# First head group's q and k copies cut into two column halves, each started after its half of the projection

## The chip, the cores and the metric

The kernel runs on one core of one Trainium2 chip. The metric is the device time of one execution in microseconds (us). A core has TensorE (PE, matmuls and transposes into PSUM), VectorE (DVE), ScalarE (ACT), GpSimd (POOL) and SyncE (SP); SP and POOL issue the DMAs here, each on a queue of its own, and 16 DMA engines move the bytes of both.

## What is computed

Two layers, each with a residual and a layer norm, on x of shape (8, 1024, 256): a graph layer with a dense weighted adjacency, then masked attention with 8 heads of 32.

```
x = layernorm(x + (adj @ x) @ W0 + b0)
q, k, v = x @ Wq + bq, x @ Wk + bk, x @ Wv + bv        # 8 heads of 32
scores = q @ k^T / sqrt(32) + (1 - adj) * -1e9
x = layernorm(x + softmax(scores) @ v @ Wo + bo)
```

## The kernel before, in words

The first layer takes the first 250 us. Then `layer_norm_2` runs the attention of one batch element after the other, eight in all. The heads are worked in two groups of four (`HG` = 4). A batch has a front and 64 steps. One step is one head and one tile of 128 queries: PE computes the scores of 128 queries against 1024 keys (L1040, two matmuls of 512 columns), DVE adds the mask and takes the extreme (L874), ACT exponentiates (L796), PE transposes the result (L1065, two sets of four), ACT and DVE copy it out of PSUM (L782, L789, L887), and PE multiplies by the values (L1086). Steps run in the order query tile, then head, so the first four steps need heads 0, 1, 2 and 3 in this order, and step 2 also needs the exponentials of step 0.

Matrices are kept as two terms, a high part and the rest (`split_terms`), so a product is three matmuls. The scores do this in one: `q_parts` holds for every head three strips of 32 partitions (high, low, high) and `k_parts` (high, high, low), 96 partitions contracted at once. A front makes them. `project_qk` (L1000) computes eight units `f` for a batch: `qk_unit` gives group, half of the columns and q or k, so units 0 to 3 are the first group in the order q first half, k first half, q second half, k second half, and units 4 to 7 the second group. ACT writes the high part (`qk_high`, L748) and DVE the low part (`qk_low`, L840, which counts up `qk_lo_ready`) into a staging tile; for the first group it is a part of `probsT` that is free then. From there DMAs within SBUF, three for each head and each of q and k, place the strips: `place_head`, L623, each 32 partitions by 1024 columns of 4 bytes, 128 KB. For the first group SP issues those of q (12), after unit 2, and POOL those of k (12), after unit 3; both go head by head. For the second group SP issues all 24.

PE's order around this is written out by hand: projection units 0 to 3, the value projections (L1009), units 4 and 5, score of step 0, unit 6, score of step 1, unit 7, score of step 2, transposes of step 0, score of step 3, and so on. PE waits ahead of the first score of each head for the head's copies (`wait_placed`), which are counted in `parts_placed` (SP) and `placed_by_pool` (POOL). Behind the copies SP's queue holds the store of the previous batch's result (`result`, which waits for POOL's normalization, L728) and the copies of the second group; behind POOL's copies stands that normalization.

Of the kernel before, what the change touches and what calls it, by code (L numbers as in the profile page):

```python
# [19 lines left out]
F32 = mybir.dt.float32  # L20
# [5 lines left out]
BANK = 512  # L26
# [13 lines left out]
def build(nc, x, adj, weights, biases, out):  # L40
# [11 lines left out]
    with ExitStack() as whole:  # L52
# [3 lines left out]
        def sem(ctx, name):  # L56
# [24 lines left out]
        layer_norm_1(nc, sb, sem, x, adj, weights, biases, x1_dram, shared,  # L81
                     (B, N, D, NT, DC, HALVES, TPH, GROUPS, SCALE))
        layer_norm_2(nc, sb, sem, x1_dram, out, shared, (B, N, D, NT, DC, HALVES, TPH, HD, HG, GROUPS))


# [373 lines left out]
def layer_norm_2(nc, sb, sem, x1_dram, out, shared, sizes):  # L459
    B, N, D, NT, DC, HALVES, TPH, HD, HG, GROUPS = sizes  # L460
# [3 lines left out]
    QF = GROUPS * 2 * HALVES  # L464
# [3 lines left out]
    PARTS = 3  # L468
# [12 lines left out]
    with ExitStack() as ctx:  # L481
# [34 lines left out]
        qk_lo_ready = sem(ctx, "qk_lo_ready")  # L516
        parts_placed = [sem(ctx, f"parts_placed{i}") for i in range(HEADS)]
        placed_by_pool = [sem(ctx, f"placed_by_pool{i}") for i in range(HEADS)]
# [24 lines left out]
        passed = sem(ctx, "passed2")  # L543

        def rows(dram, b):
            return dram[b].rearrange("(t p) d -> p t d", p=P)

        def staged(g, which):

            if g == 0:  # L550
                return probsT[:, 1, 2 * which * N:2 * (which + 1) * N].rearrange("p (w n) -> p w n", w=2)
            return x1[:].rearrange("p (w t) d -> p w (t d)", w=2) if which else q1_staged[:]
# [41 lines left out]
        def outputT(g, t):  # L594

            if t == NT - 1:
                return o_last_hi[:, g], o_last_lo[:, g]
            return fT_hi[:, g, t * P:(t + 1) * P], fT_lo[:, g, t * P:(t + 1) * P]
# [8 lines left out]
        late_low = {0: (QF - 3,), 1: (QF - 2, QF - 1)}  # L607


        pool_copies = [(hh, 1) for hh in range(HG)]  # L610

        def wait_placed(engine, head, batches):

            by_pool = sum(PARTS for hd, which in pool_copies if hd == head)
            for semaphore, copies in ((parts_placed[head], 2 * PARTS - by_pool), (placed_by_pool[head], by_pool)):
                if copies:
                    engine.wait_ge(semaphore, 16 * copies * batches)

        def place_head(queue, g, hh, which):

            parts, order = ((q_parts, (0, 1, 0)), (k_parts, (0, 0, 1)))[which]
            for r, part in enumerate(order):
                queue.dma_start(parts[r * HD:(r + 1) * HD, HG * g + hh, :].bitcast(F32),  # L623
                                staged(g, which)[hh * HD:(hh + 1) * HD, part, :]) \
                     .then_inc((placed_by_pool if g == 0 and (hh, which) in pool_copies else parts_placed)
                               [HG * g + hh], 16)

        def at(b, per, n):  # L630

            assert n > 0
            return b * per + n
# [2 lines left out]

        @block.sync
        def _(sp):
            def place(b, g):

                for hh in range(HG):
                    for which in range(2):
                        if g == 0 and (hh, which) in pool_copies:
                            continue
                        if hh == 0:
                            sp.wait_ge(qk_lo_ready, at(b, QF, 4 * g + 3 + which))
                        place_head(sp, g, hh, which)

            def load_x1(b):

                for head in range(HG, HEADS):
                    wait_placed(sp, head, b)
                sp.dma_start(x1[:], rows(x1_dram, b)).then_inc(x1_loaded, 16)

            def residual(b):
                sp.dma_start(h[:], rows(x1_dram, b)).then_inc(res_loaded, 16)

            def result(b):
                sp.wait_ge(normed, b + 1)
                sp.dma_start(rows(out, b), h[:]).then_inc(stored, 16)  # L660

            def batch(b, last):

                place(b + 1, 0)
                result(b)
                place(b + 1, 1)
                sp.wait_ge(stored, 16 * b + 16)
                residual(b + 1)
                if not last:
                    load_x1(b + 2)  # L670

            sp.wait_ge(x1_stored, 16 * B)
            residual(0)
            place(0, 0)
            place(0, 1)
            load_x1(1)
            for b in range(B - 2):
                batch(b, False)
            batch(B - 2, True)
            sp.wait_ge(normed, B)  # L680
            sp.dma_start(rows(out, B - 1)[:, 0:POOL_SHARE], h[:, 0:POOL_SHARE]).then_inc(stored, 16)
            sp.wait_ge(normed_by_dve, 1)
            sp.dma_start(rows(out, B - 1)[:, POOL_SHARE:NT], h[:, POOL_SHARE:NT]).then_inc(stored, 16)
            sp.wait_ge(stored, 16 * (B + 1))

        @block.gpsimd
        def _(pool):
            pool.memset(ones[:], 1.0).then_inc(ones_ready, 1)
            pool.wait_ge(ones_ready, 1)

            def place(b):

                pool.wait_ge(qk_lo_ready, at(b, QF, 4))
                pool.sem_inc(passed, 1)
                for hh, which in pool_copies:
                    place_head(pool, 0, hh, which)

            def batch(b, last):
                def widen(s):
                    pool.wait_ge(recip_ready, at(b, SETS, s + 1))  # L700
                    if s >= 1:
                        pool.wait_ge(recip_turned, at(b, SETS, s))
                    pool.tensor_tensor(recip_wide[:], recip[:, s, :].rearrange("p (h a) -> p h a", a=1)  # L703
                                       .broadcast_to([P, HG, HD]),
                                       ones[:].rearrange("p (a d) -> p a d", a=1).broadcast_to([P, HG, HD]),
                                       ALU.mult).then_inc(wide_ready, 1)

                def o_low(s):
                    high, low = outputT(s // NT, s % NT)
                    pool.wait_ge(o_ready, at(b, SETS, s + 1))  # L710
                    pool.tensor_tensor(low, o_full[:], high.bitcast(F32), ALU.subtract) \  # L711
                        .then_inc(o_lo_ready, 1)

                for s in range(SETS + 1):
                    if s < SETS:
                        widen(s)
                    if s >= 1:
                        o_low(s - 1)
                    if s == 2:
                        pool.wait_ge(res_loaded, 16 * b + 16)  # L720
                        pool.tensor_tensor(h[:], h[:], b_rows[:, 1:2, :].broadcast_to([P, NT, D]), ALU.add) \
                            .then_inc(res_ready, 1)
                if not last:
                    place(b + 1)
                pool.wait_ge(shift_ready, b + 1)
                pool.sem_inc(passed, 1)
                for t in range(POOL_SHARE if last else NT):
                    ins = pool.tensor_scalar(h[:, t, :], h[:, t, :], rstd[:, t:t + 1], shift[:, t:t + 1],  # L728
                                             ALU.mult, ALU.add)
                ins.then_inc(normed, 1)  # L730

            place(0)
            for b in range(B - 1):
                batch(b, False)
            batch(B - 1, True)

        @block.scalar
        def _(act):
# [32 lines left out]
            def attention(b, last):  # L771
                def take_even(i):

                    s, hh = divmod(i, HG)
                    if hh == 0:
                        if s >= 2:
                            act.wait_ge(av_done, at(b, SETS, s - 1))
                        if s == 1:
                            for head in range(HG):
                                wait_placed(act, head, b + 1)  # L780
                    act.wait_ge(turned, at(b, 2 * STEPS, 2 * i + 1))
                    act.activation(probsT_of(s)[:, hh, 0:TPH, :].rearrange("p k q -> p (k q)"),  # L782
                                   psum[:, ring_bank("even", i), :], ACT.Copy).then_inc(act_taken, 1)
# [378 lines left out]
```

## Time and profile before

| | us |
|---|---|
| median of 3 runs | 1533.12 (1531.53 to 1534.48) |
| the profiled execution | 1535.31 |
| its span, first to last instruction | 1533.5 |
| PE busy with matmuls | 1466.3 (96%) |
| DVE busy | 1164.4 (76%) |
| ACT busy | 1094.1 (71%) |
| POOL busy | 307.4 (20%) |
| mean granted TensorE clock | 0.980 |

A row of a timeline gives the start and the duration in us, engine, line, operation, the tile written and those read, the count, and in brackets the idle time of the engine ahead of it with what ended it. Matmuls overlap: the next one starts before the modelled end of the one before. A busy share near 100% therefore does not say that PE runs at its peak, and PE's clock, in tenths of full speed or as a fraction, says how fast a busy PE works. A row of stretches gives, for each engine, the busy time and the number of instructions, then the granted clock, the mean busy share of the 16 DMA engines and what they moved.

### The profile page before, as it was taken

What the parts mean: (1) busy time and instruction counts of PE and PEld (TensorE: products, weight loads), DVE (VectorE), ACT (ScalarE), POOL (GpSimd) and SP (SyncE); (2) the same over time, 40 slices, a digit from 0 to 9 for tenths busy, and PEclk for the clock granted to TensorE, in tenths of its full rate; (3) what the DMA queues carried; (4) which work ended last, traced back from release to release, by engine and by line L of the source; (5) the groups of instructions that cost most, each with busy time, mean ns of one, the idle gap of its engine ahead of it and who ended that gap; (6) DMA issues with size and microseconds to landing.
All of it is one profiled execution on the core that took longest, in us unless ns stands there. A gap on an engine that the chain in (4) does not pass through costs nothing.

```text
span 1533.5 us, 39894 instructions
## 1 busy us (share of the span) xinstructions
PE 1466.3 (96%) x15936; PEld 1234.6 (81%) x15936; DVE 1164.4 (76%) x2420; ACT 1094.1 (71%) x2002; POOL 307.4 (20%) x453
## 2 busy tenths in 40 slices
PE   7999997999999999999999989998999999999995
PEld 6888886788878887888788878887888788887884
DVE  5544345788778887888688868886888688878885
ACT  4221211799779976998599859985998689868985
POOL 5232420110022112211221022113201311132101
PEclk9999999999999999999999999999999999999998
DMA  6112223700081007200730063004500360026000
GB/s 209 56 55 86 79 82 102 173 2 2 2 206 44 2 3 185 65 2 2 164 85 2 2 144 106 2 2 116 134 2 2 78 172 2 2 58 164 1 3 28
DMA packets 64672, 100.65 MB, mean 66 GB/s; under 512 B 7536, under 2 KB 50160, under 8 KB 64496
## 3 DMA queue, kind: packets, MB, share of 16 engines
q1 hardware_dynamic: 59888, 85.61, 20.7%
q0 software_dynamic: 4608, 12.59, 3.9%
q8 instruction: 123, 2.02, 0.6%
q14 instruction: 53, 0.43, 0.1%
HBM read 31.07 MB, written 16.78 MB: 31 GB/s over the span
## 4 chain that ended last, share of the span: by engine, by line
PE 70%; SPq 5%; DMA 3%; DVE 3%; ACT 2%; issue 1%; POOL 0%; DVEq 0%
PE psum L1065 29%; PE psum L1040 18%; PE psum L1086 17%; SPq L623 5%; DMA q_parts<-probsT 3%; PE psum L1009 2%; PE psum L1000 2%; PE psum L977 1%; PE psum L1072 1%; DVE probsT L840 1%; DVE psum L874 1%; DVE stats L852 1%; DVE probsT L887 1%; ACT probs L796 0%; ACT probsT L748 0%
## 5 line engine op out<-in xcount | busy, mean ns | idle before, releaser
L874 DVE CUSTOM_DVE_ANT_0 psum<-psum,mask 128x1024 f32<-128x1024 f32 x512 | 628.9, 1228 | 141.8 <-issue 114.1
L796 ACT ACTIVATE probs<-psum,far 128x1024 f32<-128x1024 f32 x512 | 572.2, 1118 | 64.0 <-DVE far L874 54.3
L1065 PE MATMUL psum<-ident,probs 128*128 128x128 f32 x4096 | 544.8, 276 | 0.5
L1065 PEld LDWEIGHTS psum<-ident,probs 128*128 128x128 f32 x4096 | 483.9, 143 | 71.9 <-issue 25.0
L1040 PE MATMUL psum<-k_parts,q_parts 96*128 96x512 f32 x1024 | 374.3, 447 | 28.9 <-DMA q_parts<-probsT 23.1
L782 ACT ACTIVATE probsT<-psum 128x512 f32<-128x512 f32 x512 | 304.6, 595 | 53.7 <-PE psum L1065 51.1
L1086 PE MATMUL psum<-probsT,v 128*32 128x128 f32 x8192 | 276.7, 276 | 3.1 <-ACT probsT L789 3.1
L887 DVE COPY probsT<-psum 128x512 f32<-128x512 f32 x384 | 260.1, 677 | 3.3 <-PE psum L1065 3.3
L1086 PEld LDWEIGHTS psum<-probsT,v 128*32 128x32 f32 x8192 | 208.2, 109 | 45.8 <-issue 44.5
L1040 PEld LDWEIGHTS psum<-k_parts,q_parts 96*128 96x128 f32 x1024 | 157.4, 193 | 87.4 <-issue 55.4
L703 POOL TENSOR_TENSOR recip_wide<-recip,ones 128x128 f32<-128x128 f32 x128 | 51.1, 399 | 678.7 <-DVE recip L892 678.6
L410 PE MATMUL psum<-adjT_hi,x_hi 128*128 128x512 f32 x256 | 100.9, 394 | 3.5 <-POOL x_lo L206 3.5
L297 DVE TENSOR_TENSOR fT_lo<-psum,fT_hi 128x512 fp32r<-128x512 f32 x32 | 22.1, 690 | 106.5 <-ACT fT_hi L244 106.5
L244 ACT ACTIVATE fT_hi<-psum 128x512 fp32r<-128x512 f32 x32 | 19.1, 598 | 117.3 <-PE psum L410 117.3
L796 ACT ACTIVATION_READ_ACCUMULATOR probs<-psum,far 128x1 f32 x512 | 101.9, 199 | 0.0
L410 PE MATMUL psum<-adjT_hi,x_lo 128*128 128x512 f32 x256 | 99.9, 390 | 0.0
L410 PE MATMUL psum<-adjT_lo,x_hi 128*128 128x512 f32 x256 | 99.7, 389 | 0.0
L711 POOL TENSOR_TENSOR fT_lo<-o_full,fT_hi 128x128 fp32r<-128x128 f32 x112 | 51.0, 456 | 238.2 <-DVE fT_hi L901 238.2
L789 ACT ACTIVATE probsT<-psum 128x512 f32<-128x512 f32 x128 | 75.9, 593 | 0.0
L874 DVE DVE_READ_ACCUMULATOR2_ANT far<- 128x1 f32 x512 | 72.6, 142 | 0.0
L1009 PE MATMUL psum<-w_hi,fT_hi 128*128 128x256 f32 x240 | 71.9, 300 | 0.0
L1009 PE MATMUL psum<-w_hi,fT_lo 128*128 128x256 f32 x240 | 66.6, 277 | 0.0
(90 smaller groups left out, 1601.0 us busy)
## 6 DMA issues: line engine op xcount, KB each, us to landing
q_parts<-probsT SPq DMA_DIRECT2D x96, 128.0 KB, 4.4
k_parts<-probsT POOLq DMA_DIRECT2D x96, 128.0 KB, 5.8
q_parts<-q_staged SPq DMA_DIRECT2D x96, 128.0 KB, 2.8
k_parts<-x SPq DMA_DIRECT2D x96, 128.0 KB, 2.7
xin<-in_x SPq DMA_DIRECT2D x8, 1024.0 KB, 6.4
x_rows<-h SPq DMA_DIRECT2D x8, 1024.0 KB, 8.4
x<-x_rows SPq DMA_DIRECT2D x8, 1024.0 KB, 7.4
h<-x_rows SPq DMA_DIRECT2D x8, 1024.0 KB, 5.9
```

Of the source, the lines that this page charges most:

```text
L410: ins = pe.matmul(psum[:, c, :], lhsT, rhs, start=(mt == 0 and n == 0), stop=(mt == NT - 1 and n == 2))
L623: queue.dma_start(parts[r * HD:(r + 1) * HD, HG * g + hh, :].bitcast(F32), staged(g, which)[hh * HD:(hh + 1) * HD, part, :]) \
L703: pool.tensor_tensor(recip_wide[:], recip[:, s, :].rearrange("p (h a) -> p h a", a=1) .broadcast_to([P, HG, HD]), ones[:].rearrange("p (a ...
L782: act.activation(probsT_of(s)[:, hh, 0:TPH, :].rearrange("p k q -> p (k q)"), psum[:, ring_bank("even", i), :], ACT.Copy).then_inc(act_tak ...
L789: act.activation(probsT_of(s)[:, hh, TPH:NT, :].rearrange("p k q -> p (k q)"), psum[:, ring_bank("odd", i), :], ACT.Copy).then_inc(act_tak ...
L796: act.activation(probs[:, i % 2], slot(i), ACT.Exp, bias=far[:, i:i + 1], scale=-1.0, accum_out=sums[:, i // HG, i % HG:i % HG + 1]).then_ ...
L874: dve.tensor_tensor_reduce(slot(i), slot(i), mask[:, i // HG % NT, :], 1.0, FAR, ALU.add, ALU.min, far[:, i:i + 1]).then_inc(masked, 1)
L887: dve.tensor_copy(probsT_of(s)[:, hh, TPH:NT, :].rearrange("p k q -> p (k q)"), psum[:, ring_bank("odd", i), :]).then_inc(dve_taken, 1)
L1009: ins = pe.matmul(psum[:, bank, slot_cols], lhsT, rhs, start=(dc == 0 and n == 0), stop=(dc == DC - 1 and n == 2))
L1040: ins = pe.matmul(psum[:, 2 * (i % 2) + half, :], q_parts[0:PARTS * HD, head, qt * P:(qt + 1) * P], k_parts[0:PARTS * HD, head, half * BAN ...
L1065: ins = pe.transpose(psum[:, ring_bank(kind, i), t * P:(t + 1) * P], probs[:, i % 2, kt * P:(kt + 1) * P], ident[:])
L1086: ins = pe.matmul(psum[hh * HD:(hh + 1) * HD, O_BANK, 0:P], v[:, kt, head * HD:(head + 1) * HD], probsT_of(s)[:, hh, kt, :], start=(kt == ...
```

## The change

Each copy of the first head group is cut into two of 512 columns (32 partitions, 64 KB). On both queues the copies of all four heads' first half come first, and the copies of the second half follow. SP waits for the low part of unit 0 ahead of its first half and of unit 2 ahead of its second; POOL for unit 1 and unit 3. The counts that `wait_placed` waits for follow from that. The copies of the second group stay as they are, on SP.

```diff
@@ -607,25 +607,28 @@
         late_low = {0: (QF - 3,), 1: (QF - 2, QF - 1)}
 
 
-        pool_copies = [(hh, 1) for hh in range(HG)]
-
         def wait_placed(engine, head, batches):
 
-            by_pool = sum(PARTS for hd, which in pool_copies if hd == head)
-            for semaphore, copies in ((parts_placed[head], 2 * PARTS - by_pool), (placed_by_pool[head], by_pool)):
-                if copies:
-                    engine.wait_ge(semaphore, 16 * copies * batches)
-
-        def place_head(queue, g, hh, which):
+            if head < HG:
+                engine.wait_ge(parts_placed[head], 16 * HALVES * PARTS * batches)
+                engine.wait_ge(placed_by_pool[head], 16 * HALVES * PARTS * batches)
+            else:
+                engine.wait_ge(parts_placed[head], 16 * 2 * PARTS * batches)
+
+        def place_rows(queue, placed, g, hh, which, cols):
 
             parts, order = ((q_parts, (0, 1, 0)), (k_parts, (0, 0, 1)))[which]
             for r, part in enumerate(order):
-                queue.dma_start(parts[r * HD:(r + 1) * HD, HG * g + hh, :].bitcast(F32),
-                                staged(g, which)[hh * HD:(hh + 1) * HD, part, :]) \
-                     .then_inc((placed_by_pool if g == 0 and (hh, which) in pool_copies else parts_placed)
-                               [HG * g + hh], 16)
-
-
+                queue.dma_start(parts[r * HD:(r + 1) * HD, HG * g + hh, cols].bitcast(F32),
+                                staged(g, which)[hh * HD:(hh + 1) * HD, part, cols]) \
+                     .then_inc(placed[HG * g + hh], 16)
+
+        def place_first(queue, placed, b, which):
+
+            for half in range(HALVES):
+                queue.wait_ge(qk_lo_ready, at(b, QF, 2 * half + which + 1))
+                for hh in range(HG):
+                    place_rows(queue, placed, 0, hh, which, slice(half * BANK, (half + 1) * BANK))
 
         def at(b, per, n):
 
@@ -636,15 +639,13 @@
 
         @block.sync
         def _(sp):
-            def place(b, g):
+            def place_second(b):
 
                 for hh in range(HG):
                     for which in range(2):
-                        if g == 0 and (hh, which) in pool_copies:
-                            continue
                         if hh == 0:
-                            sp.wait_ge(qk_lo_ready, at(b, QF, 4 * g + 3 + which))
-                        place_head(sp, g, hh, which)
+                            sp.wait_ge(qk_lo_ready, at(b, QF, 4 + 3 + which))
+                        place_rows(sp, parts_placed, 1, hh, which, slice(0, N))
 
             def load_x1(b):
 
@@ -661,9 +662,9 @@
 
             def batch(b, last):
 
-                place(b + 1, 0)
+                place_first(sp, parts_placed, b + 1, 0)
                 result(b)
-                place(b + 1, 1)
+                place_second(b + 1)
                 sp.wait_ge(stored, 16 * b + 16)
                 residual(b + 1)
                 if not last:
@@ -671,8 +672,8 @@
 
             sp.wait_ge(x1_stored, 16 * B)
             residual(0)
-            place(0, 0)
-            place(0, 1)
+            place_first(sp, parts_placed, 0, 0)
+            place_second(0)
             load_x1(1)
             for b in range(B - 2):
                 batch(b, False)
@@ -687,13 +688,6 @@
         def _(pool):
             pool.memset(ones[:], 1.0).then_inc(ones_ready, 1)
             pool.wait_ge(ones_ready, 1)
-
-            def place(b):
-
-                pool.wait_ge(qk_lo_ready, at(b, QF, 4))
-                pool.sem_inc(passed, 1)
-                for hh, which in pool_copies:
-                    place_head(pool, 0, hh, which)
 
             def batch(b, last):
                 def widen(s):
@@ -721,7 +715,7 @@
                         pool.tensor_tensor(h[:], h[:], b_rows[:, 1:2, :].broadcast_to([P, NT, D]), ALU.add) \
                             .then_inc(res_ready, 1)
                 if not last:
-                    place(b + 1)
+                    place_first(pool, placed_by_pool, b + 1, 1)
                 pool.wait_ge(shift_ready, b + 1)
                 pool.sem_inc(passed, 1)
                 for t in range(POOL_SHARE if last else NT):
@@ -729,7 +723,7 @@
                                              ALU.mult, ALU.add)
                 ins.then_inc(normed, 1)
 
-            place(0)
+            place_first(pool, placed_by_pool, 0, 1)
             for b in range(B - 1):
                 batch(b, False)
             batch(B - 1, True)
```

## Rows read from the trace of the kernel before

**Rows 1.** List of PE's waits (who waited for whom: us in total, times, longest).

```profile
PE psum L1040 <- DMA q_parts<-probsT: 23.1, 10, 3.4
```

**Rows 2.** Timeline of PE, one front: start, duration (us), work, [idle before it].

```profile
744.78 0.39 PE L1000 MATMUL psum<-fT_hi,w_lo 128*128 128x512 f32 x1
745.01 0.40 PE L1000 MATMUL psum<-fT_lo,w_hi 128*128 128x512 f32 x1
745.44 0.70 PE L1040 MATMUL psum<-k_parts,q_parts 96*128 96x512 f32 x2
...
752.57 0.97 PE L1040 MATMUL psum<-k_parts,q_parts 96*128 96x512 f32 x2 [2.43 <-DMA q_parts<-probsT]
753.34 1.91 PE L1065 MATMUL psum<-ident,probs 128*128 128x128 f32 x8
...
757.43 1.04 PE L1065 MATMUL psum<-ident,probs 128*128 128x128 f32 x8
...
760.60 0.73 PE L1040 MATMUL psum<-k_parts,q_parts 96*128 96x512 f32 x2
```

**Rows 3.** Timeline of PE, the next front.

```profile
902.08 0.40 PE L1000 MATMUL psum<-fT_lo,w_hi 128*128 128x512 f32 x1
...
910.22 1.22 PE L1040 MATMUL psum<-k_parts,q_parts 96*128 96x512 f32 x2 [3.37 <-DMA q_parts<-probsT]
...
919.32 0.73 PE L1040 MATMUL psum<-k_parts,q_parts 96*128 96x512 f32 x2 [0.24 <-ACT probs L796]
```

**Rows 4.** Stretches: length, busy us of each engine, granted PE clock, DMA share, GB/s.

```profile
752.89:756.30 3.41, 3.41 (x14) 2.88 (x13) 2.01 (x4) 1.55 (x2) 0.00 (x0) 0.50 1.01 305
909.90:916.73 6.83, 6.51 (x24) 5.63 (x25) 3.97 (x6) 3.32 (x5) 0.00 (x0) 0.50 0.99 276
```

**Rows 5.** Stretches with the DMA engines' share and GB/s, same columns.

```profile
737.30:738.40 1.10, 1.10 (x12) 1.10 (x11) 0.93 (x9) 1.08 (x2) 0.00 (x0) 1.00 0.00 0
738.40:740.90 2.50, 2.50 (x24) 2.50 (x23) 1.80 (x5) 2.46 (x4) 1.59 (x4) 1.00 0.96 210
742.50:751.40 8.90, 7.07 (x30) 4.92 (x28) 5.73 (x9) 4.38 (x7) 6.96 (x14) 1.00 1.00 215
...
0.00:20.00 20.00, 11.80 (x52) 10.64 (x53) 5.53 (x8) 8.47 (x12) 8.29 (x11) 1.00 0.94 326
```

**Rows 6.** DMA queues (packets, MB, share), 742.50 to 751.40, then 739.35 to 740.95.

```profile
q0 software_dynamic: 498, 1.34, 71.3%
q1 hardware_dynamic: 208, 0.57, 28.8%
...
q1 hardware_dynamic: 112, 0.32, 92.0%
```

**Rows 7.** Timeline of SP's DMA issues, same front.

```profile
737.27 1.15 SPq L623 DMA_DIRECT2D q_parts<-probsT  x2
...
742.47 2.12 SPq L623 DMA_DIRECT2D q_parts<-probsT  x1
...
749.33 2.05 SPq L623 DMA_DIRECT2D q_parts<-probsT  x1
```

**Rows 8.** Timeline of POOL, same front.

```profile
739.31 5.86 POOL L623 DMA_DIRECT2D k_parts<-probsT  x12 [8.25 <-DVE probsT L840]
...
759.43 0.40 POOL L703 TENSOR_TENSOR recip_wide<-recip,ones 128x128 f32<-128x128 f32 x1 [9.92 <-DVE recip L892]
```

**Rows 9.** Timeline of VectorE (DVE), low parts of the first group's four units.

```profile
733.02 0.75 DVE L840 SCALAR_TENSOR_TENSOR probsT<-psum,b_cols,probsT 128x512 fp32r<-128x512 f32 x1 [0.62 <-ACT probsT L748]
734.40 0.75 DVE L840 SCALAR_TENSOR_TENSOR probsT<-psum,b_cols,probsT 128x512 fp32r<-128x512 f32 x1 [0.63 <-ACT probsT L748]
...
736.49 0.75 DVE L840 SCALAR_TENSOR_TENSOR probsT<-psum,b_cols,probsT 128x512 fp32r<-128x512 f32 x1
...
737.96 0.75 DVE L840 SCALAR_TENSOR_TENSOR probsT<-psum,b_cols,probsT 128x512 fp32r<-128x512 f32 x1 [0.17 <-ACT probsT L748]
```

## The prediction

> **What bounds the kernel now.** The page comes first: TensorE (PE) is the busiest engine by far, so time comes back only where PE is held up or slowed. The list of waits shows where that is: in the attention part the longest named wait of PE is for the copies that lay out q, 23.1 us in ten places [rows 1]. PE's timeline over the front of one batch, the stretch between its last projections and its first steps, shows the place [rows 2]. There are eight such fronts, one for each batch, and they repeat; from score step 6 on the batches take the same time as each other, so what the change is worth is read from the last projection ahead of score 0 to score 6.
>
> PE is ready for score 0 when its last projection matmul has run, at 745.01 + 0.23 (the pitch of these matmuls) = 745.24, and starts it at 745.44. Between score 0 and score 2 lie two projection units and score 1; then PE is idle for 2.43 us until score 2 at 752.57, which waits for the third head of q [rows 2]. Each of the scores 0 to 3 needs another head, so all four heads of the group are wanted within four steps. After the idle the granted clock is 0.50, the lower of the two levels (1.2 against 2.4 GHz), for 3.41 us; in another front, after 3.37 us idle, it is 0.50 for 6.83 us [rows 3, 4]. At that level two score matmuls take 1.22 us instead of 0.70 and eight transposes 1.91 instead of 1.04 [rows 2, 3]. Four of the eight fronts are of the first kind and four of the second. From PE's readiness to score 6 they take 760.60 - 745.24 = 15.36 us [rows 2] and 919.32 - (902.08 + 0.23) = 17.01 us [rows 3], 16.2 on the mean.
>
> **What the copies are bound by.** A head needs three copies for q (SP) and three for k (POOL), each 32 partitions by 1024 columns, 128 KB. Between 742.50 and 751.40 the DMA engines' busy share is 1.00 at 215 GB/s [rows 5]; POOL's queue moves 1.34 MB of that and SP's 0.57 MB, so 150 and 64 GB/s [rows 6]. SP issues two copies in 1.15 us while nothing is in its way (0.6 each), but in that stretch each takes some 2.1 us (four of them, from 742.47 to 751.38) [rows 7]. So the stretch is bound by bytes, not by issues, and SP has the smaller part. The forecast rests on this.
>
> The page "SBUF — State Buffer" of the Trainium skill, section "Door 1: The DMA port swizzle", says that the partition alone picks one of 16 ports and that 32 neighbouring partitions reach 8 of them; half of its 435 GB/s would be 218, and this trace agrees with 215 [rows 5]. By that rule a cut along the columns frees no port and the rate stays.
>
> **The change, part by part.**
> *Triggers.* SP now begins when the third of the four projection units has its low part (736.49 + 0.75 = 737.24; first issue 737.27), POOL after the fourth (737.96 + 0.75 = 738.71; first issue 739.31) [rows 7 to 9]. After the change SP begins after the first unit, at 733.02 + 0.75 + 0.03 = 733.80, and POOL after the second, at 734.40 + 0.75 + 0.60 = 735.75 [rows 9]. That is 3.5 us earlier on both queues. Behind these waits stand, on SP, the result and the copies of the second group, and on POOL the normalization, and all of these come later than the waits end.
>
> *Issues.* Twelve copies of 128 KB on each queue become 24 of 64 KB. Issuing alone takes SP 24 x 0.6 = 14.4 us instead of 7.2, and POOL 24 x 0.49 = 11.8 us instead of 5.86 [rows 7, 8]. POOL is then busy with issues until 747.5 instead of 745.17, and its normalization ends 2.3 us later. SP comes to the result only after its last copy, now after 751.38 [rows 7], and POOL itself has 9.92 us of idle ahead of its next work at 759.43 [rows 8], so this costs nothing; without that cover it would be 2.3 us a batch.
>
> *Order.* The loop has the half outside and the head inside. Head 0 is complete with the 15th copy of each queue, where it was the third; heads 1 to 3 with the 18th, 21st and 24th. So the first score waits behind the first halves of heads 1 to 3, which nobody wants yet.
>
> *When head 0 is there.* SP's bytes start 1.1 us after its first issue (share 0.00 up to 738.40 for an issue at 737.27 [rows 5, 7]), so at 734.9, and POOL's 1.6 us after its own (SP's queue alone moves anything until 740.95, for an issue at 739.31 [rows 6, 8]), so at 737.4. Up to there SP has moved 2.5 / 0.6 = 4.2 copies. The other 10.8 x 65.5 KB = 707 KB go beside POOL. POOL hands in 65.5 KB each 0.49 us, 134 GB/s; if it gets all of that, SP has 215 - 134 = 81 GB/s and is done after 8.7 us, at 746.1. If SP's rate stays as now, 64 GB/s, it needs 11.0 us and is done at 748.4. The same reckoning for head 2 of now (SP's ninth copy: 2.5 us at 210 GB/s are 4.0 copies up to 740.9 [rows 5], then 5 x 131 KB at 64 GB/s) gives 751.1, and it came at 752.5 [rows 2], 1.4 us later: a copy lands with its slowest engine. So the ends are 746.1 and 748.4 + 1.4 = 749.8. I take 748.5, the value at SP's measured rate, because POOL's 134 is near its 150 and the two corrections pull opposite ways.
>
> *What PE does with it.* It is ready at 745.24 and waits 748.5 - 745.24 = 3.26 us ahead of score 0, where it waited 0.2. This idle is as long as the one in [rows 3], so the granted clock falls, now under two scores and two projection units rather than under transposes. These sixteen matmuls take 16 x 0.23 = 3.7 us at full clock. In [rows 3, 4] the low level lasted until 916.73, 6.5 us past the end of the idle; in that time 3.25 us of the work gets done, and with the rest the 3.7 become 7.0 us. Heads 1 to 3 land in that time (three more copies of 0.8 to 1.0 us each) and hold nothing up. From score 2 to score 6 it was 760.60 - 752.57 = 8.03 us with one slow set of transposes in it; less 1.91 - 1.04 = 0.87 that is 7.2 at full clock [rows 2]. Sum: 3.26 + 7.0 + 7.2 = 17.5 us a front against 16.2 now, +1.3 us, times eight, +10 us. What is won at scores 2 and 3 is paid at score 0.
>
> **The rivals.**
> *A, copies at the issue pace.* If half copies were not held by bytes, head 0 would land at about 733.8 + 15 x 0.6 + 1.1 = 743.9, ahead of PE. Then 3.7 + 7.2 = 10.9 us a front, -5.3 x 8 = -42 us: 1491. For it: 326 GB/s in the first 20 us [rows 5], where the mask is loaded in pieces of 2 KB, but those go to 128 partitions. Against it: share 1.00 at 215 GB/s with 32 partitions.
> *B, SP gets all that POOL leaves.* Head 0 at 746.1 to 746.5: some 1.1 us of waiting, and a clock that stays up or falls for the short time: 1.1 + 3.7 + 7.2 = 12.0, or 13.7 with a low stretch of 3.41 us (1.7 us of work lost). -4.2 to -2.5 us a front, 1499 to 1513. This is the case on the other side, and what decides is whether head 0 lands before about 747: then the 3.5 us of earlier start outweigh the detour behind the other heads.
> *C, the forecast's wait with the short low stretch.* 3.26 + 3.7 + 1.7 + 7.2 = 15.9, -0.3 x 8: 1531, no change. For it: half of the fronts now have the short one.
> *D, a copy of 64 KB costs as much as one of 128 KB.* Then 30 - 4.2 copies at 107 GB/s take 15.8 us from 737.4, head 0 lands at 753, the wait is 8 us: +6 x 8 = +48, 1581. No row speaks for it; against it speak the 326 GB/s of small pieces. The page "DMA: Bandwidth & Descriptors" of the Trainium skill, section "Rules for kernel authors", advises to coalesce and calls transfers under 64 KB mostly overhead; it stands behind D, and no run here shows it.
>
> **How the numbers follow.** The profiled execution took 1535.31 us with a span of 1533.5, against a median of 1533.12; the sum is a difference within the span, so it is put on the median: 1533.1 + 10 = 1543. Chances: forecast 0.53, A 0.08, B 0.18, C 0.14, D 0.07. The forecast's own ends are head 0 at 747.4 (+1 us) and at 749.8 (+21 us), 1534 to 1554. The range of 8 in 10 runs from 1510, inside B, to 1560; it leaves out A, most of B's lower part, and D. About 0.2% (3 us) can be told from no change. Slower by more: the forecast but for its low edge, and D, 0.60. Within: C and that edge, less the part of C that wins a little, 0.12. Faster: A, B and that part, 0.28.
>
> **What would show it.** Right: the first copies are issued 3.5 us earlier; PE's longest idle of a front moves from ahead of score 2 to ahead of score 0 and is 2 to 4.5 us; the granted clock is 0.50 under the two projection units between the scores; the DMA share is near 1.00 at about 215 GB/s with SP's queue at 64 to 81; from PE's readiness to score 6 it takes some 17.5 us. Wrong: score 0 within 1 us of readiness (B or A), or a rate over 260 GB/s while both queues copy (A), or near 107 (D).

## The result

The changed kernel takes 1514.9 us (median of 4 runs, 1514.63 to 1516.76) against 1533.8 of the kernel before on the same chip: a ratio of 0.9873, 95% interval 0.986 to 0.9886. That is faster by 1.3% where 0.7% slower was forecast. Its profiled execution took 1514.68 us with a span of 1512.9.

The same front as in [rows 2], now on PE's timeline (start, duration, work, idle ahead of it):

```profile
738.18 0.40 PE L994 MATMUL psum<-fT_lo,w_hi 128*128 128x512 f32 x1
740.51 0.73 PE L1034 MATMUL psum<-k_parts,q_parts 96*128 96x512 f32 x2 [1.94 <-DMA q_parts<-probsT]
...
742.47 0.62 PE L1034 MATMUL psum<-k_parts,q_parts 96*128 96x512 f32 x2
...
744.60 0.70 PE L1034 MATMUL psum<-k_parts,q_parts 96*128 96x512 f32 x2
...
746.44 0.70 PE L1034 MATMUL psum<-k_parts,q_parts 96*128 96x512 f32 x2 [0.27 <-ACT probs L790]
...
751.96 0.74 PE L1034 MATMUL psum<-k_parts,q_parts 96*128 96x512 f32 x2
```

PE is ready at 738.18 + 0.23 = 738.41, starts score 0 at 740.51 after 1.94 us of listed idle, score 2 at 744.60 and score 6 at 751.96: 13.55 us from readiness to score 6, against 15.36 [rows 2] and 17.01 [rows 3]. Over all eight fronts the mean is 13.6 against 16.1, and 2.5 x 8 = 20 us is the whole difference of the spans (20.6). The rest of a batch takes the same time in both.

The listed wait of PE for q's copies is less than half of [rows 1]; the second row is the stretch from readiness to score 6, the third the stretch in which both queues copy, and the last two are that stretch's queues (columns as in [rows 4] and [rows 6]):

```profile
PE psum L1034 <- DMA q_parts<-probsT: 10.8, 10, 2.3
...
738.40:751.96 13.56, 10.62 (x58) 7.99 (x57) 10.79 (x19) 9.38 (x17) 6.76 (x14) 1.00 0.78 212
729.90:741.80 11.90, 9.96 (x69) 8.82 (x68) 5.90 (x18) 5.14 (x7) 11.86 (x25) 1.00 0.88 222
...
q0 software_dynamic: 752, 1.52, 49.4%
q1 hardware_dynamic: 808, 1.12, 38.1%
```

The granted clock is 1.00 through the whole front, where [rows 4] had 0.50 for 3.41 or 6.83 us after each idle. And while both queues copy, POOL moves 1.52 MB and SP 1.12 MB in 11.90 us, 128 and 94 GB/s, where [rows 6] had 150 and 64.

The issues of the front (SP, POOL) and the result behind them answer [rows 7, 8]:

```profile
726.98 16.55 SPq L622 DMA_DIRECT2D q_parts<-probsT  x24
744.83 0.39 SPq L661 DMA_DIRECT2D out<-h  x1
...
728.62 11.81 POOL L622 DMA_DIRECT2D k_parts<-probsT  x24 [4.39 <-DVE probsT L834]
740.47 4.33 POOL L722 TENSOR_SCALAR h<-h,rstd,shift 128x256 f32<-128x256 f32 x8
750.79 0.40 POOL L697 TENSOR_TENSOR recip_wide<-recip,ones 128x128 f32<-128x128 f32 x1 [5.99 <-DVE recip L886]
```

SP's 24 copies take 16.55 us, 0.69 each, with no issue as long as the 2.1 us of [rows 7]; POOL's take 11.81.

### The profile page after: what moved, and what is told of

Read it like the earlier page. It is cut to its first block, busy times and chain, and to the rows that moved or that the text cites. A ratio compares the mean times of both kernels' runs of the same rounds, so it can differ in the third digit from the quotient of the medians.

```text
span 1512.9 us, 40079 instructions
## 1 busy us (share of the span) xinstructions
PE 1453.9 (96%) x15936; PEld 1221.8 (81%) x15936; DVE 1160.8 (77%) x2420; ACT 1092.9 (72%) x2002; POOL 355.8 (24%) x549
## 4 chain that ended last, share of the span: by engine, by line
PE 69%; SPq 5%; ACT 3%; DVE 2%; DMA 2%; issue 1%; POOL 0%; DVEq 0%; POOLq 0%
PE psum L1059 27%; PE psum L1034 19%; PE psum L1080 17%; SPq L622 5%; PE psum L1003 2%; PE psum L994 2%; DMA q_parts<-probsT 2%; ACT probs L790 2%; PE psum L971 1%; PE psum L1066 1%; DVE psum L868 1%; DVE probsT L881 1%; DVE probsT L834 0%; ACT probsT L742 0%; ACT probsT L783 0%
## 5 line engine op out<-in xcount | busy, mean ns | idle before, releaser
L1059 PE MATMUL psum<-ident,probs 128*128 128x128 f32 x4096 | 533.0, 272 | 0.5
L1059 PEld LDWEIGHTS psum<-ident,probs 128*128 128x128 f32 x4096 | 472.8, 140 | 68.7 <-issue 21.2
L1034 PE MATMUL psum<-k_parts,q_parts 96*128 96x512 f32 x1024 | 365.9, 438 | 21.9 <-DMA q_parts<-probsT 10.8
L1034 PEld LDWEIGHTS psum<-k_parts,q_parts 96*128 96x128 f32 x1024 | 154.1, 189 | 83.7 <-issue 55.4
L622 POOL DMA_DIRECT2D k_parts<-probsT x192 | 94.6, 501 | 42.2 <-DVE probsT L834 39.7
```

The source lines that it names most:

```text
L622: queue.dma_start(parts[r * HD:(r + 1) * HD, HG * g + hh, cols].bitcast(F32), staged(g, which)[hh * HD:(hh + 1) * HD, part, cols]) \
L1034: ins = pe.matmul(psum[:, 2 * (i % 2) + half, :], q_parts[0:PARTS * HD, head, qt * P:(qt + 1) * P], k_parts[0:PARTS * HD, head, half * BAN ...
L1059: ins = pe.transpose(psum[:, ring_bank(kind, i), t * P:(t + 1) * P], probs[:, i % 2, kt * P:(kt + 1) * P], ident[:])
```

## The experiments

All ten were timed beside the kernel before; the rates, waits and clocks of the table are worked out from their traces. Rates are GB/s while POOL's copies of a front move (median of the fronts but the first); "score 0" is the wait from PE's readiness, "to score 6" the time from readiness to score 6 (means of eight fronts, us); "low clock" the time at a granted clock of 0.50 in the eight fronts. The rates are medians, so a sum can be off by one.

| kernel | POOL + SP = rate | score 0 | to score 6 | low clock | ratio to before (95%) |
|---|---|---|---|---|---|
| before | 147 + 63 = 210 | 0.2 | 16.1 | 41 | 1 |
| changed | 130 + 91 = 222 | 1.6 | 13.6 | 3 | 0.9873 (0.986 to 0.9886) |
| e1 cut alone, late | 125 + 79 = 203 | 0.0 | 17.9 | 51 | 1.0115 (1.0084 to 1.0146) |
| e2 halves outside, late | 130 + 93 = 224 | 4.7 | 18.3 | 48 | 1.0143 (1.0116 to 1.017) |
| e3 filler in the kernel before | 149 + 62 = 210 | 0.2 | 15.0 | 3 | 0.9949 (0.9933 to 0.9964) |
| e4 pairs of heads | 120 + 79 = 200 | 0.0 | 14.1 | 20 | 0.9903 (0.9872 to 0.9934) |
| e5 triples | 127 + 88 = 215 | 0.1 | 12.3 | 7 | 0.9829 (0.9806 to 0.9852) |
| e6 triples, head 3 whole | 133 + 83 = 217 | 0.2 | 11.8 | 0 | 0.9776 (0.9759 to 0.9792) |
| e7 cut, late, POOL at other heads | 134 + 101 = 235 | 5.0 | 18.6 | 51 | 1.0131 (1.0114 to 1.0147) |
| e8 POOL cut alone, late | 129 + 97 = 225 | 0.6 | 13.8 | 3 | 1.0027 (1.0004 to 1.005) |
| e9 POOL's part of the change | 115 + 110 = 225 | 2.0 | 14.1 | 10 | 0.988 (0.9854 to 0.9906) |
| e10 SP's part of the change | 193 + 56 = 250 | 4.0 | 17.8 | 48 | 1.0098 (1.0071 to 1.0126) |

**The changed kernel without its early start, head by head (e1) and with the halves outside (e2).** In `place_first`:

```diff
-            for half in range(HALVES):
-                queue.wait_ge(qk_lo_ready, at(b, QF, 2 * half + which + 1))
-                for hh in range(HG):
+            queue.wait_ge(qk_lo_ready, at(b, QF, 3 + which))
+            for hh in range(HG):                  # e1; e2 has the two loops the other way round
+                for half in range(HALVES):
```

> The cut alone: the copies of the first group are cut as in the change, but both halves start when they start now (SP after unit 2, POOL after unit 3) and go head by head, so no head waits behind another's first half. Theory 'pace': in the kernel before, POOL puts 12 copies of 128 KB into its queue within 6 us, twice as fast as they can be moved, and its backlog takes the DMA engines from SP; cut copies come in at half that pace (about 130 GB/s), so SP gets what is left, 80 to 90 GB/s instead of 64. Then head 2 of q lands about 1 to 2 us earlier than now, PE's idle ahead of score 2 shrinks from 2.4 to 3.4 us to 1 to 2 us, and the time is 1518 to 1526. Rival 'early start': the gain of the change comes from the 3.5 us of earlier start alone; then this kernel is at 1533 or slower, since it issues twice as many copies.

> As the change, half outside and head inside, but with the late start of the kernel before on both queues. Both theories: the copies land as in the changed kernel, 3.5 to 3.9 us later, so head 0 is there about 16.5 us after the low part of unit 0 (12.1 to 13.6 in the changed kernel), PE waits some 5 us ahead of score 0, the granted clock falls under the projections, and the time is 1550 to 1560. If the order were harmless, the time would be that of the cut head by head, within 3 us.

e1 is slower than the kernel before, 1.0115. SP's part rises from 63 to 79 GB/s, as "pace" had it, but head 2 comes no sooner (20 us after unit 0's low part in most fronts, 18.8 before). The rate of both together falls to 203, and SP loses its lead: ahead of POOL's first bytes, e1's front shows SP alone at the pace of its issues,

```profile
743.76:745.60 1.84, 1.84 (x18) 1.84 (x17) 1.12 (x3) 1.81 (x3) 1.27 (x3) 1.00 0.46 107
```

107 GB/s at a DMA share of 0.46, where whole copies had 210 at 0.96 [rows 5]. The theory was right on the share and wrong on the time, which is the rival's (1533 or slower). e2, with the order of the change, waits 4.7 us ahead of score 0 and drops the clock, which is the forecast's picture; against the changed kernel it shows what 3.5 us of earlier start are worth in this order, 1.0143 against 0.9873, or some 40 us. Its rate is 224: the order of halves and heads alone raises the rate over that of e1.

**A filler on PE in the kernel before (e3).** In `score`, ahead of `wait_placed`, with `FILL = 9`:

```diff
+                    if i == 2:
+                        pe.wait_ge(probs_ready, at(b, STEPS, 1))
+                        for n in range(FILL):
+                            pe.matmul(psum[:, n % 2, :], q_parts[0:PARTS * HD, 0, 0:P],
+                                      k_parts[0:PARTS * HD, 0, 0:BANK], start=True, stop=True)
```

> The kernel before with nothing changed in its copies, but with nine matmuls of 512 columns (some 2.1 us, their result is overwritten by score 2) put on PE where it sits idle ahead of score 2. Theory 'clock': much of what a front loses now is the granted clock of 0.50 that follows the idle; with PE kept busy the clock stays at 1.00, a front takes about 13.7 us from readiness to score 6 instead of 16.1, and the time is 1513 to 1520, although the copies land when they land now. Rival 'wait': what counts is when the copies land; then the time stays within 3 us of 1533 or rises by what the matmuls overrun.

The same front in e3, PE's scores 2, 3 and 6, and the stretch up to score 6:

```profile
750.17 0.73 PE L1046 MATMUL psum<-k_parts,q_parts 96*128 96x512 f32 x2 [0.55 <-DMA q_parts<-probsT]
...
752.32 0.73 PE L1046 MATMUL psum<-k_parts,q_parts 96*128 96x512 f32 x2 [0.55 <-DMA q_parts<-probsT]
...
757.56 0.73 PE L1046 MATMUL psum<-k_parts,q_parts 96*128 96x512 f32 x2
...
742.60:757.50 14.90, 12.67 (x67) 9.57 (x66) 10.96 (x19) 9.46 (x17) 4.68 (x9) 1.00 0.97 245
```

The copies land when they did, the clock stays at 1.00 in seven of eight fronts (in the last one score 1 waited for 2.12 us, and it fell for 3.41 us), and from score 2 to score 6 PE now takes 757.56 - 750.17 = 7.39 us instead of 8.03 or 9.10 [rows 2, 3]. The time falls by 0.5%, about 8 us: less than "clock" expected (1513 to 1520, and 13.7 us a front where 15.0 came), more than "wait" allowed. Part of the shortfall is that score 3 now waits for its head (0.55 us here). If what the clock costs and what the late heads cost add up, some 8 of the 20 us of the change are the clock and the rest is earlier heads; that they add was not shown.

**Another order: pairs (e4), triples (e5), triples with head 3 whole (e6).** e4 runs both halves of heads 0 and 1 first, then those of 2 and 3; e5 and e6:

```diff
             for half in range(HALVES):
                 queue.wait_ge(qk_lo_ready, at(b, QF, 2 * half + which + 1))
-                for hh in range(HG):
+                for hh in range(HG - 1):
                     place_rows(queue, placed, 0, hh, which, slice(half * BANK, (half + 1) * BANK))
+            place_rows(queue, placed, 0, HG - 1, which, slice(0, N))      # e6; in e5 two halves
```

In e6 `wait_placed` counts three copies for head 3 instead of six.

> The change with another order: first halves of heads 0 and 1, second halves of heads 0 and 1, then the same for heads 2 and 3, on both queues, with the same early start. Head 0 is complete with the 9th copy of a queue instead of the 15th, head 1 with the 12th instead of the 18th; heads 2 and 3 with the 18th and 24th as 21st and 24th before. If what is left of the front's loss in the changed kernel is the wait of 0.8 to 2.5 us ahead of score 0, it goes: a front takes 11.5 to 12.5 us from readiness to score 6 instead of 13.6, the time is 1500 to 1507. If the last copies bound the front anyway (head 3 lands 17.5 to 18.4 us after unit 0's low part in either order), the wait moves to score 3 and the time is 1510 to 1515.

> The change with a third order: first halves of heads 0 to 2, second halves of heads 0 to 2, then both halves of head 3, on both queues, early start. Head 0 is complete with the 12th copy, head 1 with the 15th, heads 2 and 3 with the 18th and 24th. Theory 'order of need': head 0 lands some 10 to 11 us after unit 0's low part, ahead of PE's readiness at 11.5, the wait ahead of score 0 (1.55 us on the mean in the changed kernel) goes and no other idle takes its place but up to 1 us ahead of score 3: 12.0 to 12.8 us from readiness to score 6, 1502 to 1509 us. Rival 'rate by order': the DMA rate falls as it did with pairs (200 GB/s in both queues together, where the changed kernel has 222), heads 2 and 3 land 1 to 2 us later, and the idle gathers ahead of score 2 or 3 and drops the clock: 1513 to 1521 us.

> As the order by triples, but head 3 is placed by whole copies of 1024 columns, since both its halves are there by then: 21 copies a queue instead of 24. Theory 'order of need': the last copy of SP is issued some 1 us earlier, 1500 to 1508 us. Rival 'rate by order': as by triples, within 3 us of it.

In e4 score 0 no longer waits, and yet it is not faster than the change (0.9903, with an interval that overlaps); neither of its expected times came (1519.9 us). PE's scores 2 and 3 of the same front and the stretch around the second, then score 2 of another front of e4 and the stretch behind it:

```profile
745.19 0.73 PE L1035 MATMUL psum<-k_parts,q_parts 96*128 96x512 f32 x2 [2.03 <-DMA q_parts<-probsT]
...
747.07 1.22 PE L1035 MATMUL psum<-k_parts,q_parts 96*128 96x512 f32 x2
...
746.00:749.41 3.41, 3.41 (x17) 3.04 (x16) 2.92 (x4) 2.02 (x4) 0.17 (x1) 0.51 0.76 250
...
1057.24 0.70 PE L1035 MATMUL psum<-k_parts,q_parts 96*128 96x512 f32 x2 [2.16 <-DMA k_parts<-probsT]
...
1057.20:1060.60 3.40, 3.14 (x20) 2.47 (x20) 2.48 (x4) 1.75 (x4) 3.40 (x7) 1.00 0.30 63
```

The wait has moved to score 2, in one piece of 2.03 us in the first of these fronts, and takes the clock with it (0.51), as in five of the eight; in the second, after 2.16 us, the clock stayed at 1.00. The rate of pairs is 200, as low as e1's. With three heads in a round (e5) the rate is 215 and head 0 (the 12th copy) lands ahead of PE in all fronts but two; the idle is spread thin, though two fronts still lose the clock, and the time is 1509.9 us, just over the 1502 to 1509 of "order of need". With a whole copy for head 3 SP has three issues less. e6 is the fastest of all, 8 us below e5, as "order of need" had it:

```profile
PE psum L1036 <- DMA q_parts<-probsT: 1.8, 4, 0.6
...
734.87:746.70 11.83, 10.83 (x61) 8.30 (x59) 11.27 (x19) 9.45 (x17) 5.51 (x11) 1.00 0.94 237
```

1.8 us of waiting for q's copies in the whole run, the clock 1.00 in all eight fronts, and 1502.1 us (1499.31 to 1502.48), a ratio of 0.9776: 0.01 below the change.

**POOL at other heads than SP (e7).** As e1, with `for hh in ((0, 1, 2, 3), (2, 3, 0, 1))[which]`.

> As the cut alone (late start, head by head), with one difference: POOL goes through the heads in the order 2, 3, 0, 1, so that SP reads partitions 0 to 63 while POOL reads 64 to 127, and the other way round. Scores 0 and 1 then wait for POOL's last copies, so the time rises to some 1570 to 1590 us; what is looked at is the rate while both queues copy. Theory 'partitions': two queues that read neighbouring partitions slow each other: the rate rises from 203 to 220 GB/s or more and SP's part from 79 to over 90. Rival: the rate depends on the order of the halves alone; it stays at 203 and 79. The page SBUF - State Buffer of the Trainium skill, section Door 1: The DMA port swizzle, puts partitions 0 to 63 on one half of the ports and 64 to 127 on the other, which is what the first theory would rest on.

The queues and the stretch in which both copy, first of e1, then of e7:

```profile
q0 software_dynamic: 760, 1.57, 55.7%
q1 hardware_dynamic: 706, 0.98, 37.4%
...
745.60:758.00 12.40, 9.29 (x50) 7.42 (x49) 7.43 (x13) 5.72 (x10) 12.36 (x26) 1.00 0.93 206
```

```profile
q0 software_dynamic: 746, 1.55, 50.8%
q1 hardware_dynamic: 816, 1.12, 28.0%
...
745.70:757.20 11.50, 6.92 (x37) 5.73 (x36) 3.22 (x7) 2.10 (x4) 11.46 (x24) 0.86 0.79 232
```

206 GB/s become 232, at a lower busy share (0.93, then 0.79), and SP's 0.98 MB in 12.40 us become 1.12 in 11.50. Nothing differs but which heads, and so which partitions, the two queues read at a time. The time itself was over-estimated (1570 to 1590 expected, 1555 measured); which part of the estimate was too long is not shown. The page "SBUF — State Buffer" of the Trainium skill, section "Door 1: The DMA port swizzle", gives partitions 0 to 63 one half of the ports and 64 to 127 the other; the run agrees, though the strips written were the same in both and only the reads were moved apart.

**Only POOL cut, late (e8).** POOL's copies as in e1, SP's as in the kernel before.

> Only POOL's copies are cut (head by head, late start); SP's are whole as before. Theory 'pace': POOL hands in its bytes half as fast, so SP's whole copies get 80 GB/s instead of 63 while both queues copy, as in the cut alone (79), and head 2 of q lands 1.5 to 2.5 us earlier than in the kernel before; heads 2 and 3 of k land later, by 1 us or less ahead of q's. The time is 1522 to 1530. Rival 'piece': SP's share rose in the cut alone because SP's own copies got smaller; then SP stays at 63 here, q lands as before, and the time is 1533 to 1540.

The queues while both copy (738.80 to 750.80):

```profile
q0 software_dynamic: 750, 1.55, 59.8%
q1 hardware_dynamic: 438, 1.18, 39.9%
```

SP's whole copies, untouched, move 1.18 MB in 12.0 us, 98 GB/s instead of 64 [rows 6]. This is "pace", and "piece" has fallen, though by the time it looks the other way round. Head 2 of q lands some 4 us earlier than before, more than expected, and k's heads 2 and 3 now land behind q's, not ahead of them. The fronts are 2.3 us shorter, yet the time does not fall (1.0027). The list of PE's waits, then POOL, SP and PE later in the same batch, show where it went:

```profile
PE psum L1067 <- POOL recip_wide L698: 17.5, 7, 3.2
...
737.36 11.81 POOL L622 DMA_DIRECT2D k_parts<-probsT  x24 [7.95 <-DVE probsT L835]
749.20 4.33 POOL L723 TENSOR_SCALAR h<-h,rstd,shift 128x256 f32<-128x256 f32 x8
...
778.89 4.52 POOL L716 TENSOR_TENSOR h<-h,b_rows 128x2048 f32<-128x2048 f32 x1 [4.71 <-DMA h<-x_rows]
...
753.56 0.39 SPq L662 DMA_DIRECT2D out<-h  x1
...
773.00 0.58 SPq L658 DMA_DIRECT2D h<-x_rows  x1
...
783.82 0.33 PE L1067 MATMUL psum<-ident,recip_wide 128*128 128x128 f32 x1 [3.24 <-POOL recip_wide L698]
```

POOL issues its 24 copies until 749.17, normalizes until 753.53, SP stores the result at 753.56, issues the 24 copies of the second group behind it and only then the load of the residual (773.00). POOL's addition of a bias to it runs 778.89 to 783.41, and behind that stands the small tile that PE waits for, 3.24 us here, 17.5 us in all in the list of waits; after two of these waits the clock falls as well, outside the fronts. In the changed kernel POOL begins 3.5 us sooner, and that wait is 0.8 us in all.

**One queue of the change at a time (e9, e10).** One queue as in the change, the other as in the kernel before:

```diff
+            if which == 0:                        # e9; in e10 which == 1
+                queue.wait_ge(qk_lo_ready, at(b, QF, 3 + which))
+                for hh in range(HG):
+                    place_rows(queue, placed, 0, hh, which, slice(0, N))
+                return
```

> POOL's part of the change alone: its k copies are cut, halves outside, early start; SP's q copies are whole and start after unit 2, as in the kernel before. Theory 'pace' (SP's rate is what POOL leaves, 90 to 97 GB/s beside a POOL that hands in 130): k of all heads lands at 11 to 16 us after unit 0's low part as in the changed kernel, q of head 0 near 9, of head 1 near 13.5, of head 2 near 16.5, of head 3 near 18; a front takes 12.5 to 13.5 us from readiness to score 6 and the time is 1505 to 1517, about what the whole change gives. Rival 'SP's start': SP's earlier start is what the change lives on; then this kernel is at 1525 or more.

> SP's part of the change alone: its q copies are cut, halves outside, early start; POOL's k copies are whole and start after unit 3, as in the kernel before. Theory 'pace': as soon as POOL's whole copies come, SP falls to some 63 GB/s as in the kernel before, its 15th copy is there at 13 to 14 us after unit 0's low part and its 24th near 20 to 21; a front takes 15 to 17 us and the time is 1525 to 1540. Rival 'SP's start': 1508 to 1520.

The counts in `wait_placed` follow. POOL's part alone gives what the whole change gives, 0.988 against 0.9873, so "SP's start" has fallen; 1517.2 us is at the upper edge of what "pace" expected. By another path, though: SP has 110 GB/s beside POOL's 115, q of head 0 is there 8 to 9 us after unit 0's low part, and score 0 waits for k, which lands at 12.7 to 15.0 and not near 11. SP's part alone makes the kernel slower, 1.0098, as "pace" had it and by more (1550 us where 1525 to 1540 were expected). The same front in e10: the queues while both copy (744.80 to 752.60); then the two scores and the first two projections after score 0 on PE, and the granted clock:

```profile
q0 software_dynamic: 553, 1.49, 75.4%
q1 hardware_dynamic: 347, 0.48, 19.0%
...
753.62 1.22 PE L1039 MATMUL psum<-k_parts,q_parts 96*128 96x512 f32 x2 [3.91 <-DMA q_parts<-probsT]
754.64 0.63 PE L999 MATMUL psum<-fT_hi,w_hi 128*128 128x512 f32 x1
755.07 0.63 PE L999 MATMUL psum<-fT_hi,w_lo 128*128 128x512 f32 x1
...
759.67 0.63 PE L1039 MATMUL psum<-k_parts,q_parts 96*128 96x512 f32 x2
...
751.70:758.53 6.83, 4.91 (x12) 3.85 (x13) 1.99 (x4) 1.09 (x2) 1.81 (x4) 0.50 0.54 140
```

Of 1.97 MB POOL takes 1.49 and SP 0.48, 62 GB/s; PE is idle for 3.91 us ahead of score 0, the clock is 0.50 for 6.83 us, a projection matmul takes 0.43 us instead of 0.23, and score 2 starts 6.05 us after score 0.

## Why the prediction was wrong

**What held.** The triggers: SP's first issue at 726.98 and POOL's at 728.62 come 0.03 and 0.29 us after the low parts of units 0 and 1. The order: score 0 is the one that waits now, for the 15th copies (SP's in seven fronts, POOL's in one). The issue cost: POOL 11.81 us for 11.8 forecast; SP's came to 16.55 for 14.4. The cover of the normalization: it ends at 744.80, the result goes out at 744.83, and PE's wait for the small tile that POOL makes behind it is 0.8 us in the whole run. The prediction took the cover from POOL's 9.92 us of idle [rows 8]; e8 shows that it is good for only a few us more, since the residual comes behind the result. From score 2 to score 6 it took 7.36 us for 7.2, on the mean 7.5.

**The step that failed** is the time at which head 0 is there. The prediction gave SP 64 GB/s beside POOL, "because POOL's 134 is near its 150", and put head 0 at 748.5, 14.7 us after unit 0's low part; measured are 12.2 to 13.6 us. SP had 94 GB/s, over both ends that the prediction named (64 and 81). The 64 was the rate beside a POOL with a backlog: before the change POOL's twelve copies are issued within 5.86 us [rows 8], 268 GB/s for a system that moves 215, and as long as that queue is full it has over two thirds of the engines. After it, POOL hands in what it is given time for, and SP gets the rest. e8 and e10 decide this: beside an uncut POOL SP has 63 with whole copies (before) and 56 with cut ones (e10), beside a cut POOL 97 with whole ones (e8) and 91 with cut ones (the change). The second part of the miss is the total, 222 instead of 215; in e1, e2, e4 and e7 it moves between 200 and 235 with the order of halves and heads, and e7 shows that the heads which the two queues read at one time count. Why a full POOL queue takes more than half was not tried.

One term erred the other way. Ahead of POOL's first bytes SP was to move 4.2 copies in 2.5 us; it moved two, 0.13 MB. That stretch, and the time from issue to landing of SP's copies in the stretch where both copy:

```profile
728.12:729.72 1.60, 1.60 (x8) 1.17 (x7) 1.58 (x6) 0.69 (x1) 1.09 (x3) 1.00 0.35 82
...
q_parts<-probsT SPq DMA_DIRECT2D x18, 64.0 KB, 3.2
```

With that put right and SP at 64 GB/s, head 0 would have come later still, so the time of head 0 shows only part of the error in SP's share.

**What followed from it.** The wait ahead of score 0 was 1.55 us on the mean instead of 3.26, and after waits of that length the clock stayed at 1.00 in seven of eight fronts (it fell, for 3.41 us, only in the first, after 2.47 us). So the sixteen matmuls took 744.60 - 740.51 = 4.1 us in the front shown and 4.6 on the mean instead of 7.0, and the sum came to 1.55 + 4.6 + 7.5 = 13.6 instead of 17.5. The chain of reasons behind the wait was right where the wait was as long as forecast: in e10 head 0 lands 14.8 to 15.8 us after unit 0's low part, PE waits 4.0 us on the mean, the clock falls, and a front takes 17.8 us.

**The rivals.** It went as B: head 0 at 746.0 to 747.4 on the scale of the prediction, and SP with what POOL leaves. B's price with a clock that stays up was 12.0; the 13.6 are a wait longer by 0.4 us, sixteen matmuls longer by 0.9 and 0.3 more behind score 2. That B's other price, 13.7 with a low stretch, comes so near is luck, since one front in eight had that stretch; the 1514.9 us lie just over B's 1499 to 1513. A is out in its time, as head 0 came after PE's readiness and the DMA share was 0.88 at 222 GB/s. Its mechanism comes nearer: SP's 24 copies in 16.55 us are 95 GB/s handed in, and 94 were moved. With 0.69 us an issue and 3.2 us to landing in place of 0.6 and 1.1, A's own sum gives 733.8 + 15 x 0.69 + 3.2 = 747.4. In the changed kernel, then, "what POOL leaves" and "what SP hands in" are the same number; e8, where SP is given less than it hands in, shows the first. D is out: while both queues copy, pieces of 64 KB moved 222 GB/s, not 107. The advice of the page "DMA: Bandwidth & Descriptors" of the Trainium skill, section "Rules for kernel authors", to coalesce did not bind in that stretch. Where SP copies alone it did: 82 GB/s here and 107 in e1, for 210 with whole copies [rows 5].

## What to carry to other kernels

A share measured between two DMA queues holds only for the backlog it was measured with: before it is carried over, compare what the queues hand in with the rate at which both drain. Where both together stayed near that rate (133 and 95 against 222, the change), each moved about what it handed in (128 and 94); where one queue handed in more, the other fell short of its own pace (SP 56 in e10, where it moved 103 alone; POOL 115 of 133 in e9). A long queue on one engine can be the reason why another engine's copies are late, and cutting the first one's copies then helps the second. When copies start early and their order is not the order of need, a wait only moves; the order that covers the first consumers and spreads the rest (e6) was worth another 1%.

## What the runs showed that was not expected

- A queue can be made faster by changing the other: SP's untouched copies went from 63 to 97 GB/s when POOL's were cut (e8).
- Two queues that read different halves of the partitions moved 235 GB/s; going through the same heads in the same order, 203 (e7, e1).
- One idle of 2.03 us ahead of score 2 was followed by the low clock, while 2.16 us ahead of the same score in another front was not (e4): the length of one idle alone does not tell.
- A front that is 2.3 us shorter can leave the time where it was, when the engine that paid for it (POOL, e8) is needed 30 us later.
